# Layer 0's recurrence in a two-layer block: the output fraction from one exponential, and one activation table for logarithm and exponential

**Profiler page.** The page is one execution under the profiler, slowest core; times in us unless marked ns, Lnnn a source line. Parts: engine busy times, 40 slices in busy tenths (PEclk is TensorE's granted clock), DMA queues, the critical chain, the costliest instruction groups (busy, mean ns, idle before and its releaser), DMA issues. The chain is left out here.

```text
span 442.4 us, 6194 instructions
## 1 busy us (share of the span) xinstructions
PE 409.2 (93%) x1923; PEld 305.7 (69%) x1924; DVE 293.6 (66%) x710; ACT 207.5 (47%) x390; POOL 129.4 (29%) x143
## 2 busy tenths in 40 slices
PE   6996888888999999999998899899999979999997
PEld 6453737445677777777776636787677858798886
DVE  4899986898444444444444465989786998886542
ACT  2598935473222222222222237482796487722430
POOL 1000011003777777777777500601000010010000
PEclk9989788997999999999999969999999998999999
DMA  7986665890333233333239249911500000000001
GB/s 272 418 377 150 150 154 142 305 425 26 100 103 107 98 104 107 95 101 106 101 101 276 74 162 369 331 74 28 185 1 0 1 1 1 1 1 35 12 1 48
DMA packets 24010, 56.89 MB, mean 129 GB/s; under 512 B 4528, under 2 KB 15794, under 8 KB 22996
## 3 DMA queue, kind: packets, MB, share of 16 engines
q1 hardware_dynamic: 18564, 41.80, 28.0%
q0 software_dynamic: 5424, 14.82, 10.2%
HBM read 46.10 MB, written 10.50 MB: 128 GB/s over the span
## 5 line engine op out<-in xcount | busy, mean ns | idle before, releaser
L732 PE MATMUL bank<-arena,tile_mem 128*128 x224 | 75.6, 460 | 0.0
L1406 POOL DMA_INDIRECT tile_mem<-h_dram,gidx x57 | 56.1, 984 | 52.5 <-DVE gidx L1784 35.5
L1394 POOL TENSOR_TENSOR rstd<-ve,mhalf 128x2 f32<-128x2 f32 (+1 forms) x14 | 11.2, 800 | 192.1 <-DVE ve L1533 192.1
L1413 POOL DMA_INDIRECT y_dram<-norm,didx x56 | 55.4, 990 | 22.7 <-issue 13.7
L1800 DVE TENSOR_TENSOR tile_mem<-tile_mem,bank 128x176 f32<-128x176 f32 x56 | 18.9, 338 | 62.3 <-ACT tile_mem L1204 62.3
L748 PE MATMUL bank<-arena,tile_mem 88*128 x224 | 57.9, 380 | 0.8 <-DVE tile_mem L1795 0.8
L748 PEld LDWEIGHTS bank<-arena,tile_mem 88*128 88x128 f32 x224 | 42.4, 189 | 15.8 <-issue 1.0
L843 PE MATMUL bank<-x_r,f_r 128*128 128x512 f32 x192 | 46.6, 403 | 0.8 <-DVE x_r L1980 0.7
L732 PEld LDWEIGHTS bank<-arena,tile_mem 128*128 128x128 f32 x224 | 38.2, 190 | 11.8
L1204 ACT ACTIVATE tile_mem<-bank 128x176 f32<-128x176 f32 x56 | 17.8, 317 | 57.4 <-PE bank L732 57.4
L843 PEld LDWEIGHTS bank<-x_r,f_r 128*128 128x128 f32 x192 | 36.9, 194 | 10.0 <-issue 0.8
(11 more groups left out here) (290 smaller groups left out, 740.7 us busy)
## 6 DMA issues: line engine op xcount, KB each, us to landing
arena<-w_gu SPq DMA_DIRECT2D x3, 2112.0 KB, 12.3
arena<-w_dn SPq DMA_DIRECT2D x4, 1408.0 KB
arena<-w_gu SPq DMA_DIRECT2D x2, 2464.0 KB, 21.1
arena<-y_dram SPq DMA_DIRECT2D x6, 768.0 KB, 9.0
arena<-w_f SPq DMA_DIRECT2D x6, 512.0 KB, 6.9
arena<-wmod SPq DMA_DIRECT2D x3, 512.0 KB, 9.1
arena<-wmod SPq DMA_DIRECT2D x2, 768.0 KB, 10.7
arena<-y_dram SPq DMA_DIRECT2D x4, 384.0 KB, 5.5
```

The lines of the kernel that those rows point to most:

```text
L732: mm = pe.matmul(bank[2 + r % 2][:, 0:2 * M], xgT[r % 2][:, k * P:(k + 1) * P], gu[:, bass.ds(e[k], 2 * M)], start=(k == 0), stop=(k == CT ...
L1406: pool.indirect_dma_start(out=xg[j % 4], out_offset=None, in_=h2_dram, in_offset=bass.IndirectOffsetOnAxis(ap=gidx[:, j:j + 1].bitcast(U32 ...
L1413: pool.indirect_dma_start(out=y_dram, out_offset=bass.IndirectOffsetOnAxis(ap=didx[:, j:j + 1].bitcast(U32), axis=0), in_=yt[j % 4], in_of ...
```

**Timings so far.**

- three runs: 440.52, 442.95, 444.48 us
- median: 442.95 us
- the profiled execution, from its first to its last instruction: 442.4 us
- busy PE / PEld / DVE / ACT / POOL: 93 / 69 / 66 / 47 / 29%

**Reference program.**

```python
def step(carry, kv):                       # o: running maximum of the exponents
    p, q, o = carry
    kt, vt = kv
    no = jnp.maximum(o, u + kt)
    A = jnp.exp(o - no)
    Bc = jnp.exp(u + kt - no)
    y = (A * p + Bc * vt) / (A * q + Bc)   # the output of this token
    no2 = jnp.maximum(w + o, kt)
    A2 = jnp.exp(w + o - no2)
    B2 = jnp.exp(kt - no2)
    return ((A2 * p + B2 * vt, A2 * q + B2, no2), y)
```

**Change tried.** The output fraction is divided by A through and through: y = (p + e v) / (q + e) with e = exp(z). z is bounded at FAR = 40: `output_exps` takes one Relu of 40 - z and one Exp of 40 minus that, which is exp(min(z, 40)). In `sums` v times e goes to mz, Q and PP are read without a weight, so three element-wise operations stand behind the scans instead of five; the signals per unit on exp_ready go from four to three. FAR comes from a column `far` that DVE fills at the start, and ACT waits for it once. The table set `natural_log_exp_and_others` is asked for by name at two places: ahead of the first Exp, and at the head of each `inverses`. Q of a unit is read by the denominator now, so the Q scan of the next waits for den_ready.

```diff
--- before.py
+++ after.py
@@ -74,6 +74,9 @@
 START = -1.0e38
 
 
+FAR = 40.0
+
+
 (P_TD, P_TF, P_B1, P_CB, P_BA, P_BX, P_LAM, P_C0, P_C1, P_TOK, P_J, P_ZERO, P_CODE) = (
     0, 2, 4, 7, 10, 13, 17, 20, 24, 28, 36, 37, 38)
 P_COLS = P_CODE + NT * TOPK
@@ -160,6 +163,7 @@
         modcol = sb("modcol", [P, 2, 6 * CT, B])
         wneg = sb("wneg", [P, CT])
         lead = sb("lead", [P, 2, CT])
+        far = sb("far", [P, 1])
         gacol = sb("gacol", [P, 3, CT * B])
         gb0 = sb("gb0", [P, B, C])
         sh_mem, sh_mem_at = sb_at("sh_mem", [P, CT * 2 * SHM + SHT * C])
@@ -375,8 +379,8 @@
         gates_done, gates_ready, a_ready, a2_ready, mult_ready, hs_ready = [sem(n) for n in (
             "gates_done", "gates_ready", "a_ready", "a2_ready", "mult_ready", "hs_ready")]
         had_done, had_ready, f2_ready = sem("had_done"), sem("had_ready"), sem("f2_ready")
-        mhalf_ready, sp_ready, pads_ready, ix_ready, a2min_ready = [sem(n) for n in (
-            "mhalf_ready", "sp_ready", "pads_ready", "ix_ready", "a2min_ready")]
+        fills_ready, sp_ready, pads_ready, ix_ready, a2min_ready = [sem(n) for n in (
+            "fills_ready", "sp_ready", "pads_ready", "ix_ready", "a2min_ready")]
 
         hT_whole, h1_whole, hc_whole = sem("hT_whole"), sem("h1_whole"), sem("hc_whole")
 
@@ -987,6 +991,7 @@
             act.wait_ge(par_in, 32)
             act.activation(silc[:, :], par[:, P_C0:P_C0 + 8], ACT.Silu).then_inc(silc_ready, 1)
 
+            act.preload_act_table_set("natural_log_exp_and_others")
             step(act.activation(wneg[:, :], par[:, P_TD:P_TD + CT], ACT.Exp))
             settle()
             step(act.activation(wneg[:, :], wneg[:, :], ACT.Copy, scale=-1.0))
@@ -1030,13 +1035,12 @@
 
             def output_exps(u):
 
+                if u == 0:
+                    act.wait_ge(fills_ready, 2)
                 r, m = rz[u % 2], mz[u % 2]
-                over = step(act.activation(r, m, ACT.Relu))
-                step(act.activation(m, m, ACT.Relu, scale=-1.0))
-                settle(over)
-                act.activation(r, r, ACT.Exp, scale=-1.0).then_inc(exp_ready, 1)
-                settle()
-                act.activation(m, m, ACT.Exp, scale=-1.0).then_inc(exp_ready, 1)
+                step(act.activation(r, m, ACT.Relu, bias=far[:, :], scale=-1.0))
+                settle()
+                act.activation(r, r, ACT.Exp, bias=far[:, :], scale=-1.0).then_inc(exp_ready, 1)
 
             def receptances(b):
                 for u in range(CT * b, CT * (b + 1)):
@@ -1386,7 +1391,7 @@
             def inverse_root(n):
 
                 if n == 0:
-                    pool.wait_ge(mhalf_ready, 1)
+                    pool.wait_ge(fills_ready, 1)
                 for h in range(NORM_PARTS[n]):
                     w = TB // NORM_PARTS[n]
                     ts = slice((n % B) * TB + w * h, (n % B) * TB + w * (h + 1))
@@ -1452,13 +1457,14 @@
             step, settle = counter(dve, dve_step)
             tt, ts_, stt = dve.tensor_tensor, dve.tensor_scalar, dve.scalar_tensor_tensor
 
-            dve.memset(mhalf[:, :], -0.5).then_inc(mhalf_ready, 1)
+            dve.memset(mhalf[:, :], -0.5).then_inc(fills_ready, 1)
             dve.memset(eoff[:, 0:1], 0)
             dve.memset(ones16[:, :], 1.0)
             dve.memset(onesE[:, :], 1.0)
             dve.memset(O[:, 0:1], START)
             dve.memset(Q[:, 0:1], 0.0)
             step(dve.memset(PP[:, 0:1], 0.0))
+            dve.memset(far[:, :], FAR).then_inc(fills_ready, 1)
             dve.wait_ge(par_in, 32)
             dve.tensor_copy(tri16[:, :], con[:, K_TRI:K_TRI + P])
             dve.tensor_copy(iota16[:, :], con[:, K_IOTA:K_IOTA + P])
@@ -1590,21 +1596,20 @@
                 a1, a2_, r, m = t1[u % 2], t2[u % 2], rz[u % 2], mz[u % 2]
                 v = bank[2 + 3 * (u % CT) + 1][:, :]
                 dve.wait_ge(rvk_done, RVK_COUNT[u][1])
-                dve.wait_ge(exp_ready, 4 * u + 1)
+                dve.wait_ge(exp_ready, 3 * u + 1)
                 weighted = step(tt(Bv, a2_, v, ALU.mult))
-                dve.wait_ge(exp_ready, 4 * u + 2)
+                dve.wait_ge(exp_ready, 3 * u + 2)
+                if u:
+                    dve.wait_ge(den_ready, u)
                 step(dve.tensor_tensor_scan(Q[:, 1:S + 1], a1, a2_, 0.0, ALU.mult, ALU.add))
                 settle(weighted)
                 step(dve.tensor_tensor_scan(PP[:, 1:S + 1], a1, Bv, 0.0, ALU.mult, ALU.add))
-                dve.wait_ge(exp_ready, 4 * u + 4)
-                settle()
-                step(tt(a2_, r, PP[:, 0:S], ALU.mult))
-                step(tt(r, r, Q[:, 0:S], ALU.mult))
-                settle()
-                tt(r, r, m, ALU.add).then_inc(den_ready, 1)
-                tt(m, m, v, ALU.mult).then_inc(v_used, 1)
+                dve.wait_ge(exp_ready, 3 * u + 3)
+                tt(m, r, v, ALU.mult).then_inc(v_used, 1)
                 dve.wait_ge(v_used, u + 1)
-                step(tt(a2_, a2_, m, ALU.add))
+                settle()
+                tt(r, r, Q[:, 0:S], ALU.add).then_inc(den_ready, 1)
+                step(tt(a2_, m, PP[:, 0:S], ALU.add))
 
             def outputs(u):
```

More of the change, by code:

```diff
@@ L1598, in sums @@
                 step(dve.tensor_tensor_scan(PP[:, 1:S + 1], a1, Bv, 0.0, ALU.mult, ALU.add))
-                dve.wait_ge(exp_ready, 4 * u + 4)
+                dve.wait_ge(exp_ready, 3 * u + 3)
+                tt(m, r, v, ALU.mult).then_inc(v_used, 1)
+                dve.wait_ge(v_used, u + 1)
                 settle()
-                step(tt(a2_, r, PP[:, 0:S], ALU.mult))
-                step(tt(r, r, Q[:, 0:S], ALU.mult))
-                settle()
-                tt(r, r, m, ALU.add).then_inc(den_ready, 1)
-                tt(m, m, v, ALU.mult).then_inc(v_used, 1)
-                dve.wait_ge(v_used, u + 1)
-                step(tt(a2_, a2_, m, ALU.add))
+                tt(r, r, Q[:, 0:S], ALU.add).then_inc(den_ready, 1)
+                step(tt(a2_, m, PP[:, 0:S], ALU.add))
             def outputs(u):
```

**Effect.** Run time went down by 0.81%.

| | before | after |
|---|---|---|
| median (lowest to highest), 11 runs each | 442.23 us (440.1 to 444.48) | 438.89 us (437.19 to 439.72) |
| profiled execution, first to last instruction | 442.4 us | 437.4 us |
| busy PE / DVE / ACT | 409.2 / 293.6 / 207.5 us | 406.4 / 288.4 / 201.9 us |

The ratio is 0.9919, with a 95% interval of 0.9896 to 0.9942: 3.6 us faster, by 2.6 to 4.6, within the range on record (435.6 to 441.8) and 0.8 us above the time forecast. By the 1% border (438.5 us) it counts as the same, to which the prediction gave 0.46, with a gain that is clear of noise. The profiled pair shows 5.0 us.

What follows compares the result with a forecast made beforehand. PE was busy 93% of the span, but DVE was taken to bound the changed stage; second projection ending at 63.4 instead of 68.24 gave 4.8 us: 442.95 - 4.8 = 438.1 us, range 435.6 to 441.8.

Steps and rivals of the forecast that it cites:

- 1% border: Whole-kernel time of 438.5 us, about 4.4 us of gain, beyond which a measurement can tell a change from none.
- The 1.32 with which the prediction moves outputs 0: Recurrence, start of layer 0's first outputs: 35.62 now, 34.3 after, set by the table load ahead of the reciprocal's Exp.
- The wait and the memset: Layer start and ahead of unit 0: added memset on DVE and semaphore wait, costed at nothing, under 0.1 us without cover.
- Rival C: ACT table switches: by the drain rule outputs 0 start at 32.9, 1.4 earlier still; gain about 6.2, 436.7 us; chance 0.03.
- D: ACT tables: loads still placed ahead of Ln and Exp beside the preload; gain 1.7, 441.3 us; chance 0.05.
- Rival A: Second projection on PE: pause goes, but lower clock there or in more of the first; gain 3.1, 439.8 us; chance 0.24.
- Rival B: First projection on PE: shorter gap ahead, 2.4 GHz from 46.5 or so; gain 6.1, 436.8 us; chance 0.20.
- Rival E: PE from 44.9 through the second projection: lower clock holds, ending 8.1 us later than now; 451 us; chance 0.04.
- from there to gidx I move everything by 4.8: From the columns behind the second projection to the expert index list: the whole 4.8 us gain carries through.
- last sign of being wrong: Expert gathers behind gidx: the prediction is wrong if the gain at 68 us is not there.
- My estimate of 1 us either way: PE from 69 to 106 us: where lower-clock stretches fall may change the time by 1 us either way.

**Why the prediction came out as it did.**

**The parts.** DVE: 3.07 us from P scan to the next unit forecast, 3.02 measured. ACT: 1.34 forecast, 21.11 - 19.75 = 1.36 in the trace for unit 0. Table loads: two fewer, 1.28 each, and Exp starts 0.03 us behind the end of Ln. (The 1.32 with which the prediction moves outputs 0 is 0.03 more than its own 1.29 for a load; nothing hangs on it.) The wait and the memset that it put at nothing show nowhere: ACT's first output part starts as closely behind the state exponentials as before, 1.04 us behind the start of their pair (19.75 - 18.71; 19.44 - 18.40). The drain of 1.38 us that the Trainium skill (ScalarE: Activation LUTs, What ACT_TABLE_LOAD costs) adds to a switch is not there: the load of 1.28 starts at 31.51, 0.02 behind the end of the sigmoids (30.40 + 1.09), ends at 32.79, and Ln starts at 32.80. Rival C falls, and D too.

**The order.** Outputs 0 were forecast 1.32 earlier, measured 1.29 from the first scan; DVE's idle time ahead of them about 2 us, measured 2.08; first preload 44.9 on before's clock, measured 45.30 - 0.31 = 44.99; second projection without idle time and 3.6 us long, measured 3.72; columns 4.8 earlier, measured 4.59. The run with five operations shows that DVE is the cause, the sigmoids first that ACT pins outputs 0. Rival A's slow second projection did not show in any profile of the change. Rival B's fast first one did not show in either of them; with PE's gaps ahead of it filled it came, and then brought about what B promised at the columns (6.05 us earlier, 6.1 promised). Rival E did not come.

**The step that failed** is "from there to gidx I move everything by 4.8". 3.3 us arrived, so that the prediction's last sign of being wrong, a gain that is not there at the gathers, came in part. The small products of the router and the transposes met the lower clock at another point: from 67.6 to 74.5 us instead of 73.8 to 77.2, with the first router products inside it (3.34 us). It was so in both profiles of the change (1.3 and 2.6 us lost), and with PE's idle time ahead of them filled those products took 1.97 again. In the filled change columns to gidx took 34.5 us. Why the lower stretch begins earlier behind earlier columns is not shown. My estimate of 1 us either way was too small, and had the wrong middle.

**The time.** 442.95 - 4.8 = 438.1 against 438.89. That this is only 0.8 off is partly luck: the median of before, 442.95 from three runs, is 442.23 from eleven. The gain itself was forecast as 4.8 and measured as 3.3 between the medians and 3.6 by the ratio; the forecast's ratio, 438.1 / 442.95 = 0.989, lies at the edge of the interval, just outside. The loss behind the columns makes up the difference: 4.6 - 1.3 = 3.3. By the time alone rival A (439.8) would fit as well, but its slow second projection is in neither trace. That the spans differ by 5.0 is in part the layer 1 stretch; why it comes in one run and not in the next was not settled.

**What to carry to other kernels.**

Add up a change along the chain, engine by engine, and ask at each wait who came last: the table load was worth 0.4 us alone and 1.3 behind the shorter sums, and ACT's savings without DVE's gave no shorter time. A gain upstream can move small matmuls into a stretch at TensorE's lower clock, so count the stretches at 1.2 GHz in both traces before reading a difference of spans as the change. Where PE idles ahead of critical products, cheap matmuls into a free bank can be worth as much as the arithmetic saved: filled through, the change went from 0.992 to 0.981 of before, and the kernel before, in which lower stretches remained, to 0.993. Try all such places together; one alone gave nothing that the times could show.

**What was not expected of the hardware.**

Filling PE's gaps through brought the mean granted clock of the changed kernel's runs from 0.96 or 0.97 to 0.99 or 1.00. The stretches at the lower level cost 3.0 us at the shared expert (13.56 against 10.56 for the same 24 entries), 1.6 in layer 1, and 1.4 at the router's products, and they come and go from one run of a kernel to the next. Filling in one place gave 0.993 and 0.995 of before, no better than none.
